# A post-norm transformer layer: K and V of two chunks of x in eight PSUM banks, and the order of VectorE's work in the second half of the FFN

**Trace summary.** One profiled execution on the slowest core, in us unless ns is written; L12 is line 12 of the kernel. 1 busy time (PEld: TensorE's weight loads), 2 busy tenths in 40 slices (PEclk: granted clock), 3 DMA queues, 4 the chain that ended last, 5 costly groups with the idle time before them and its releaser, 6 DMA issues.

```text
span 1352.9 us, 18654 instructions; the slowest of 8 cores (1347.6 to 1352.9 us)
## 1 busy us (share of the span) xinstructions
PE 1272.3 (94%) x6824; PEld 615.9 (46%) x6824; DVE 849.3 (63%) x1215; ACT 443.1 (33%) x545; POOL 80.0 (6%) x150
## 2 busy tenths in 40 slices
PE   4999999998987999999999999999999999999996
PEld 1444455555554444444444444444444444444442
DVE  0222477776787364877676766667795397675853
ACT  0031477776778556320223232321010400000014
POOL 4000000000001000100000000000001000000000
PEclk9999999999999999999999999999999999999998
DMA  9999999999979897995767777774452855444416
GB/s 151 178 253 290 305 282 287 292 268 272 288 273 340 260 346 280 323 340 181 282 229 265 293 252 270 248 265 179 164 195 90 306 187 179 154 145 138 148 54 250
DMA packets 47474, 321.52 MB, mean 238 GB/s; under 512 B 5264, under 2 KB 5520, under 8 KB 11536
## 3 DMA queue, kind: packets, MB, share of 16 engines
q1 hardware_dynamic: 26352, 188.12, 41.2%
q0 software_dynamic: 21024, 132.13, 32.2%
HBM read 324.42 MB, written 16.78 MB: 252 GB/s over the span
## 4 chain that ended last, share of the span: by engine, by line
PE 78%; DVE 8%; DMA 6%; issue 4%; ACT 2%; POOL 1%; DVEq 0%; SPq 0%; ACTq 0%; POOLq 0%
PE ps L894 41%; PE ps L1091 21%; PE ps L413 5%; DMA X<-xT 4%; PE ps L369 3%; PE ps L353 3%; PE ps L473 2%; DMA ST<-w_sb 2%; ACT PT L487 2%; PE ps L514 2%; DVE XR L536 2%; DVE PT L496 1%; DVE QT L423 1%; DVE BNS L547 1%; DVE ACC L319 1%
## 5 line engine op out<-in xcount | busy, mean ns | idle before, releaser
L894 PE MATMUL ps<-XT,QNL 128*128 128x512 bf16 x2144 | 463.1, 379 | 0.0
L894 PEld LDWEIGHTS ps<-XT,QNL 128*128 128x128 bf16 x2144 | 209.8, 98 | 252.7
L1091 PE MATMUL ps<-W2Q,G 128*128 128x512 bf16 x1376 | 298.4, 379 | 5.6 <-DVE X L1098 4.7
L1091 PEld LDWEIGHTS ps<-W2Q,G 128*128 128x128 bf16 x1376 | 134.3, 98 | 169.6 <-issue 8.8
L487 ACT ACTIVATE PT<-ps 128x768 bf16<-128x768 f32 (+3 forms) x176 | 148.7, 867 | 102.9 <-PE ps L473 100.1
L588 DVE SCALAR_TENSOR_TENSOR QNL<-ST,SM,QNL 128x1024 bf16<-128x1024 f32 x134 | 172.1, 1285 | 14.3 <-DVE QNL L586 0.5
L907 ACT ACTIVATE SIL<-ps,SM 128x512 f32<-128x512 f32 x58 | 39.8, 687 | 333.7 <-PE ps L894 333.7
L413 PE MATMUL ps<-X,WQ 128*128 128x512 bf16 x512 | 131.1, 381 | 5.0 <-DVE QT L423 4.2
L588 DVE SCALAR_TENSOR_TENSOR W2Q<-W2F,SM,W2Q 128x1024 bf16<-128x1024 f32 x88 | 110.9, 1260 | 9.2
L917 DVE SCALAR_TENSOR_TENSOR G<-ps,SM,SIL 128x512 bf16<-128x512 f32 x58 | 43.1, 749 | 110.1 <-PE ps L894 110.1
L316 ACT ACTIVATE ST<-ST 128x1024 f32<-128x1024 f32 (+1 forms) x71 | 92.8, 1308 | 55.3 <-DMA ST<-w_sb 55.2
(11 more groups left out here) (72 smaller groups left out, 807.6 us busy)
## 6 DMA issues: line engine op xcount, KB each, us to landing
ST<-w_sb SPq DMA_DIRECT2D x167, 1024.0 KB, 8.7
W2F<-w_sb POOLq DMA_DIRECT2D x80, 1024.0 KB, 7.2
X<-xT POOLq DMA_DIRECT2D x16, 512.0 KB, 50.9
WQ<-wq_sb POOLq DMA_DIRECT2D x16, 512.0 KB, 12.1
XR<-xq POOLq DMA_DIRECT2D x8, 1024.0 KB, 33.4
x1spill<-XR POOLq DMA_DIRECT2D x8, 1024.0 KB, 14.9
out<-X SPq DMA_DIRECT2D x7, 1024.0 KB, 3.9
W2F<-w_sb POOLq DMA_DIRECT2D x8, 768.0 KB, 6.0
```

The lines of the kernel that those rows point to most:

```text
L894: t = put("pe", lambda e, ec=ec: e.matmul(bank(b), qn(k)[:, ec * 128:(ec + 1) * 128], XT[:, ec * 1024 + hf * 512:ec * 1024 + (hf + 1) * 51 ...
L1091: return put("pe", lambda e: e.matmul(bank(t), G[hc][:, t * 128:(t + 1) * 128], W2Q[j % 5][:, hl * 512:(hl + 1) * 512], start=(hc == 0), s ...
```

**Timings so far.**

| | us |
|---|---|
| median of 3 runs | 1358.9 (1357.72 to 1359.15) |
| the profiled execution, its time | 1354.55 |
| its span on the slowest core | 1352.9 |
| TensorE busy | 1272.3 (94%) |
| VectorE busy | 849.3 (63%) |
| ScalarE busy | 443.1 (33%) |

**Task.**

```python
def _L0_attn_ref(x, Wq, bq, Wk, bk, Wv, bv):      # x [4, 2048, 2048], H 16, G 4, D 128
    q = jnp.einsum('bse,hed->bhsd', x, Wq) + bq[None, :, None, :]
    kg = jnp.einsum('bse,ged->bgsd', x, Wk) + bk[None, :, None, :]
    vg = jnp.einsum('bse,ged->bgsd', x, Wv) + bv[None, :, None, :]
    ...
    scores = jnp.einsum('bhqd,bhkd->bhqk', q, k) * (1.0 / np.sqrt(d))
    scores = jnp.where(causal[None, None, :, :], -jnp.inf, scores)
    attn = jax.nn.softmax(scores, axis=-1)
    out = jnp.einsum('bhqk,bhkd->bhqd', attn, v)
    ...
def _L0_ffn_ref(x, w1, w3, w2):                   # ternary_quant: clip(round(w / s), -1, 1) * s, s = mean |w|
    w1q, w3q, w2q = ternary_quant(w1), ternary_quant(w3), ternary_quant(w2)
    g = _silu(x @ w1q.T) * (x @ w3q.T)            # hidden 5461
    return g @ w2q.T

x = _layernorm(x + _L0_attn_ref(x, ...), axis=-1)
x = _layernorm(x + _L0_ffn_ref(x, ...), axis=-1)
```

**Change tried.** K of chunks 2 and 3 is computed together, in eight banks, block of E by block of E, as the blocks of Wk, X2 and X3 arrive in that order; Wk lies in memory by blocks of E. The last four blocks go bank by bank. V of both chunks follows, in eight banks, by quarters of Wv. Chunks 0 and 1 are done as before. The first load of a w1 tile now waits for X0, which is loaded third. In the second half of the FFN the eight evacuations of a block come ahead of the statistics, which for the first three blocks stand behind the quantization of the tiles to come; at the last block each tile is finished at once and tile 7 is scaled and stored in four pieces.

```diff
--- before.py
+++ after.py
@@ -124,7 +124,7 @@
     d_xT = nc.dram_tensor("xT", [4, 128, 8192], F32, kind="ExternalInput").ap()
     d_xq = nc.dram_tensor("xq", [8, 128, EE], F32, kind="ExternalInput").ap()
     d_wq = nc.dram_tensor("wq_sb", [HH, 128, 2048], F32, kind="ExternalInput").ap()
-    d_wk = nc.dram_tensor("wk_sb", [GG, 128, 2048], F32, kind="ExternalInput").ap()
+    d_wk = nc.dram_tensor("wk_sb", [128, 8192], F32, kind="ExternalInput").ap()
     d_wv = nc.dram_tensor("wv_sb", [128, 8192], F32, kind="ExternalInput").ap()
     d_w1 = nc.dram_tensor("w1_sb", [NHC, 128, 2048], F32, kind="ExternalInput").ap()
     d_w3 = nc.dram_tensor("w3_sb", [NHC, 128, 2048], F32, kind="ExternalInput").ap()
@@ -142,7 +142,7 @@
 
 
     X = [at("X%d" % c, (R0, R0 + 16384, R1, R1 + 16384)[c], 8192, BF16) for c in range(4)]
-    WK = [at("WK%d" % g, R1 + 32768 + g * 4096, 2048, BF16) for g in range(GG)]
+    WK = at("WK", R1 + 32768, 8192, BF16)
     WV = at("WV", R1 + 49152, 8192, BF16)
     XR = [at("XR%d" % s, R1 + s * 8192, 2048, F32) for s in range(8)]
     KT = [at("KT%d" % g, R2 + g * 4096, 2048, BF16) for g in range(GG)]
@@ -214,23 +214,23 @@
         t_cf = dma("sp", CFT[:], d_cf, "cf")
         t_cb = dma("sp", CB[:], d_cb, "cb")
         t_bv = dma("sp", BV[:], d_bv, "bv")
-        CHUNKS = (2, 3, 0, 1)
-        t_wk, t_wv, t_x = [None] * GG, [None] * 2, [[None] * 4 for _ in range(4)]
-
-        def load_x(c):
+
+
+        ROWS = [(0, 1), (1, 2)] + [(r, r + 2) for r in range(2, NEC, 2)]
+        t_xk, t_wv, t_x = [None] * NEC, [None] * 4, [[None] * 4 for _ in range(2)]
+        for n, (r0, r1) in enumerate(ROWS):
+            cols = slice(r0 * 512, r1 * 512)
+            for dst, src in ((WK, d_wk), (X[2], d_xT[2]), (X[3], d_xT[3])):
+                t = dma("pool", dst[:, cols], src[:, cols], "xk%d" % n)
+            for r in range(r0, r1):
+                t_xk[r] = t
+        for qu in range(4):
+            t_wv[qu] = dma("pool", WV[:, qu * 2048:(qu + 1) * 2048],
+                           d_wv[:, qu * 2048:(qu + 1) * 2048], "wv%d" % qu)
+        for c in range(2):
             for qu in range(4):
                 t_x[c][qu] = dma("pool", X[c][:, qu * 2048:(qu + 1) * 2048],
                                  d_xT[c][:, qu * 2048:(qu + 1) * 2048], "x%d%d" % (c, qu))
-
-        t_wk[0] = dma("pool", WK[0][:], d_wk[0], "wk0")
-        load_x(CHUNKS[0])
-        for g in range(1, GG):
-            t_wk[g] = dma("pool", WK[g][:], d_wk[g], "wk%d" % g)
-        for hf in range(2):
-            t_wv[hf] = dma("pool", WV[:, hf * 4096:(hf + 1) * 4096],
-                           d_wv[:, hf * 4096:(hf + 1) * 4096], "wv%d" % hf)
-        for c in CHUNKS[1:]:
-            load_x(c)
         t_wq = [None] * HH
         q_done = [None] * HH
 
@@ -284,7 +284,7 @@
                 sp_at[0] += 1
                 w, r = ab_tile[i] if kind == "a" else WT[i]
                 t = dma("sp", ST[s][:], (d_w1 if w == "w1" else d_w3)[r], "st%d" % s,
-                        slot_free[s] + (t_x[3] if kind == "a" and i == 0 else []))
+                        slot_free[s] + (t_x[0] if kind == "a" and i == 0 else []))
                 slot_free[s] = None
                 if kind == "a":
                     t_ab[i], ab_slot[i] = t, s
@@ -341,62 +341,72 @@
 
 
         bfree = [[] for _ in range(8)]
+        t_kend, t_vend = [None] * 4, [None] * 4
+
+        def k_mm(b, c, g, ec):
+            return put("pe", lambda e: e.matmul(
+                bank(b), WK[:, ec * 512 + g * 128:ec * 512 + (g + 1) * 128],
+                X[c][:, ec * 512:(ec + 1) * 512], start=(ec == 0), stop=(ec == NEC - 1)),
+                (bfree[b] if ec == 0 else []) + [t_xk[ec] if c > 1 else t_x[c][ec // 4]],
+                sig=(ec == NEC - 1))
+
+        def k_out(b, c, g, t):
+            t_kend[c] = t
+            t = put("dve", lambda e: e.tensor_scalar(
+                KT[g][:, c * 512:(c + 1) * 512], bank(b), CFT[:, C_BK + g:C_BK + g + 1], CSM,
+                ALU.add, ALU.mult), [t, t_cf])
+            bfree[b] = [t]
+
+        def v_mm(b, c, tt, ec):
+            return put("pe", lambda e: e.matmul(
+                bank(b), X[c][:, ec * 512 + tt * 128:ec * 512 + (tt + 1) * 128],
+                WV[:, ec * 512:(ec + 1) * 512], start=(ec == 0), stop=(ec == NEC - 1)),
+                (bfree[b] if ec == 0 else []) + [t_wv[ec // 4]], sig=(ec == NEC - 1))
+
+        def v_out(b, c, tt, t):
+            t_vend[c] = t
+            kb = c * 4 + tt
+            t = put("dve", lambda e: e.tensor_tensor(
+                vt4[:, kb * 4:kb * 4 + 4, 0:128],
+                bank(b).rearrange("p (g d) -> p g d", g=4),
+                BV[:].rearrange("p (g d) -> p g d", g=4), ALU.add), [t, t_bv])
+            bfree[b] = [t]
+            return t
+
+
+        CG = [(c, g) for c in (2, 3) for g in range(GG)]
+        for ec in range(NEC - 4):
+            for g in range(GG):
+                for c in (2, 3):
+                    k_mm(CG.index((c, g)), c, g, ec)
+        for b, (c, g) in enumerate(CG):
+            for ec in range(NEC - 4, NEC):
+                t = k_mm(b, c, g, ec)
+            k_out(b, c, g, t)
+        t_o = [None] * 8
+        for qu in range(4):
+            for b, (c, tt) in enumerate(CG):
+                for ec in range(qu * 4, qu * 4 + 4):
+                    t = v_mm(b, c, tt, ec)
+                if qu == 3:
+                    t_o[b] = v_out(b, c, tt, t)
+        for b in range(8):
+            put("dve", lambda e, b=b: e.tensor_scalar(
+                vo4[:, b * 4:b * 4 + 4, 0:129], vt4[:, (8 + b) * 4:(9 + b) * 4, 0:129],
+                CFT[:, C_OTH + b:C_OTH + b + 1], None, ALU.mult), [t_o[b], t_ones])
+
         u = 0
-        kv_done = []
-        t_kend, t_vend = [None] * 4, [None] * 4
-        for c in CHUNKS:
+        for c in range(2):
             for g in range(GG):
-                b = u % 8
+                for ec in range(NEC):
+                    t = k_mm(u % 8, c, g, ec)
+                k_out(u % 8, c, g, t)
                 u += 1
-                p.wait("pe", bfree[b] + [t_wk[g]])
+            for tt in range(4):
                 for ec in range(NEC):
-                    t = put("pe", lambda e, b=b, g=g, c=c, ec=ec: e.matmul(
-                        bank(b), WK[g][:, ec * 128:(ec + 1) * 128], X[c][:, ec * 512:(ec + 1) * 512],
-                        start=(ec == 0), stop=(ec == NEC - 1)),
-                        [t_x[c][ec // 4]], sig=(ec == NEC - 1))
-                t_kend[c] = t
-                t = put("dve", lambda e, b=b, g=g, c=c: e.tensor_scalar(
-                    KT[g][:, c * 512:(c + 1) * 512], bank(b), CFT[:, C_BK + g:C_BK + g + 1], CSM,
-                    ALU.add, ALU.mult), [t, t_cf])
-                bfree[b] = [t]
-            bs = [(u + tt) % 8 for tt in range(4)]
-            u += 4
-            t_pv = [None] * 4
-
-            def v_mm(tt, ecs):
-                b = bs[tt]
-                for ec in ecs:
-                    t_pv[tt] = put("pe", lambda e, b=b, c=c, tt=tt, ec=ec: e.matmul(
-                        bank(b), X[c][:, ec * 512 + tt * 128:ec * 512 + (tt + 1) * 128],
-                        WV[:, ec * 512:(ec + 1) * 512],
-                        start=(ec == 0), stop=(ec == NEC - 1)),
-                        (bfree[b] if ec == 0 else []) + [t_wv[ec // 8]], sig=(ec == NEC - 1))
-
-            def v_out(tt):
-                kb = c * 4 + tt
-                t = put("dve", lambda e, b=bs[tt], kb=kb: e.tensor_tensor(
-                    vt4[:, kb * 4:kb * 4 + 4, 0:128],
-                    bank(b).rearrange("p (g d) -> p g d", g=4),
-                    BV[:].rearrange("p (g d) -> p g d", g=4), ALU.add), [t_pv[tt], t_bv])
-                bfree[bs[tt]] = [t]
-                if kb >= 8:
-                    t = put("dve", lambda e, kb=kb: e.tensor_scalar(
-                        vo4[:, (kb - 8) * 4:(kb - 7) * 4, 0:129], vt4[:, kb * 4:kb * 4 + 4, 0:129],
-                        CFT[:, C_OTH + kb - 8:C_OTH + kb - 7], None, ALU.mult), [t, t_ones])
-                return t
-
-            if c == CHUNKS[0]:
-
-                for tt in range(4):
-                    v_mm(tt, range(8))
-                for tt in range(4):
-                    v_mm(tt, range(8, NEC))
-            else:
-                for tt in range(4):
-                    v_mm(tt, range(NEC))
-            for tt in range(4):
-                kv_done = [v_out(tt)]
-            t_vend[c] = t_pv[3]
+                    t = v_mm(u % 8, c, tt, ec)
+                kv_done = [v_out(u % 8, c, tt, t)]
+                u += 1
         for _ in range(PRE):
             drain(abs_go("act", 1))
 
@@ -1098,8 +1108,11 @@
             tok = put("dve", lambda e: e.scalar_tensor_tensor(
                 xs, bank(t), col(SM, S_NS + 2), xs, ALU.mult, ALU.add), [t_bank[t], t_x1[t]])
             bfree[t] = [tok]
+            return tok
+
+        def x2_stats(c, t, tok):
             return put("dve", lambda e: e.bn_stats(
```

(30 more changed lines are left out.)

**Outcome.** New time over old: 0.997, so close to no change.

The kernel takes 1354.9 us (median of 20 runs) where the one before takes 1358.9 us (20 runs). The ratio is 0.997, with a 95% interval of 0.9963 to 0.9977. That is faster by 4 us, a third of the 11 us that were forecast, and the forecast range of 1341 to 1358 us holds it. The ratio leaves out one execution of each kernel (1568.4 and 1453.4 us) in a slower state of the chip, which strikes any kernel.

A forecast was written before the change was run, and what follows sets the result against it. It took the K and V projections at the start (bound by transfers, later TensorE) and the program's end behind the last matmul to carry the sum: 1358.9 - 9 + 5 - 3 - 4 = 1348 us, range 1341 to 1358.

The forecast's parts named there:

- the start's own term, 9 us gained: K and V projections at the start: less early idle time, so they end near 131 us, 9 us sooner.
- 12.6 MB take 37 us, with the slow first 10 us about 42 us: Start: time to load the 12 MiB of float32 that K's matmuls follow, at 336 GB/s of source.
- The 29 matmuls behind the last row take 6 us.: K and V projections: 29 matmuls after the last row take 6 us, the other 384 take 83 us.
- 2 us for packets half as long: Give-back: 2 us taken off the gain because the new transfers' packets are half as long.
- if short packets cost a fifth of the rate: Rival: K ends 8 us later, starved weight tiles hold attention 10 us, 1363 us in all; slower was given 0.08.
- I take back 3 us there: Attention: 3 us given back, as weight tiles start 4 MiB or 12 us later while attention starts sooner.
- 3 us of it go: FFN: of TensorE's 4.7 us wait for evacuations, 3 us go with the statistics out of the way.
- 4 us less: End of the program: tile 6 leaves about 4 us sooner and tile 7 in four pieces, saving 4 us.

**Why the prediction was right in direction and wrong in size.**

The forecast was 1348 us, made of 9 us gained in the K and V projections, 5 us taken back for short packets and in attention, 3 us gained at the evacuations and 4 us at the end. Measured were 1354.9 us against 1358.9, ratio 0.997 (0.9963 to 0.9977). The direction is right only because the end of the program gave more than the start cost; for the start itself the direction was wrong.

**The main cause.** The change is the sum of a gain of about 10 us in the second half of the FFN and a loss of about 6 us at the start. With the FFN part put on the kernel before alone, the ratio is 0.9928 (0.9908 to 0.9948), 9.8 us faster; the whole change has 0.997. The start loses because x and Wk are now read in pieces of 2 and 4 KB out of rows that lie 32 KB apart in memory. The last row that K needs then lands at 55.4 us, and the projections end 8.6 us later than before (median over the cores, 146.8 against 138.2 us). With only the source laid out so that the pieces lie next to each other, the last row lands at 46.2 us, the projections end at 138.4 us and the ratio is 0.9942; with pieces of four blocks of E, which are reads of 8 KB, they end at 135.1 us and the ratio is 0.9927.

The 8.6 us are from one profiled execution of each kernel, and that of the kernel before ran 4.4 us below its median; the 6 us are the difference of two ratios and good to about 3 us. The change was measured in one series and its variants in a second, each against the kernel before, which took 1358.9 us in the first and 1354.4 us in the second.

**The failed step: the start's own term, 9 us gained, and in it "12.6 MB take 37 us, with the slow first 10 us about 42 us".** I took the rate of the old transfers (168 GB/s written) for new ones that differ in shape. From 20 to 40 us they moved 138 GB/s (core 3), and the 16 DMA engines, which before had ended a piece within 1.7 us of each other (core 3), came to be 16 us apart, while K's last row waits for the slowest of them. Even where the rate holds, with pieces of four blocks, the last row lands at 44.7 us and not at 42. That the same 12 MiB were there at 44.6 to 46.1 us before (cores 3 and 2), in the trace that I had, would have said so. The miss is 16.1 us (projections over at 131 us forecast, at 147.1 us found on core 3). Of it 2.7 us are of this kind (44.7 - 42); 9.2 us are the wide rows (55.4 us, and 46.2 us with the pieces laid next to each other); 1.5 us are left between that and the longer pieces (46.2 - 44.7); and 2.7 us are the next point (8.7 - 6).

**"The 29 matmuls behind the last row take 6 us."** There were 30, and they took 8.7 us. At the pace of the stretch that follows (64 in 13.8 us) they would have taken 6.5 us. The rest is the clock:

```profile
50.00:60.00 10.00, 4.77 (x13) 1.59 (x13) 1.50 (x2) 0.00 (x0) 0.00 (x0) 0.51 1.06 171
```

From 50 to 60 us the granted clock was 0.51 on average on that core, near the lower of its two levels, 1.2 GHz; from 50.0 to 55.4 us TensorE had done one matmul. With pieces of four blocks 32 matmuls took 7.1 us at a clock of 1.00. But with the same pieces issued in halves the last row landed just as soon (43.4 us), TensorE had waited no longer (20.3 against 21.8 us), and 32 matmuls took 8.7 us at 0.81. So a wait for data can cost some of the work behind it besides its own length; in which cases it does, these runs don't show.

**"2 us for packets half as long".** Right that the new transfers would cost something, wrong in the mechanism, and too small by about 9 us (55.4 - 44.7 = 10.7 us at the last row). A packet of 2 KB takes 204 ns when its source lies near and one of 4 KB 399 ns, so length alone costs 2%.

**The rival, "if short packets cost a fifth of the rate".** I had named it as the strongest way to the other side, with K 8 us later than forecast, 10 us lost in attention to starved weight tiles, and 1363 us in all. Its condition came true: the rate fell by a fifth (173 GB/s before and 138 GB/s after, from 20 to 40 us), though the reads' shape in memory is the cause and not the packets. The start did gain nothing. The weight tiles were starved too: from 125 to 240 us ScalarE waited 8.6 to 14.4 us for them on each of the 8 cores, and at most 1.8 us before. But that cost no time that shows: from the end of the projections to the first half of the FFN both kernels take 432 us. This, and the larger gain in the FFN, is why 1363 us did not come.

The Trainium skill, page "DMA: Bandwidth & Descriptors", section "Latency and other measured facts", has a row on strides of large powers of two in memory. It is for copies with rows of 16 KiB, begins at a stride of 512 KiB with 207 GB/s where the full rate is 214, and explains the loss, as an inference, by streams that fall on the same channels. The trace here shows a loss already at 32 KB, where the rate of 4 KB reads is 138 against 170 GB/s with the pieces next to each other; but with reads of 8 KB at the same stride it is 169 GB/s, so the length of the read matters too. Whether the cause is the same, and why the engines drift apart, is left open.

**"I take back 3 us there", in attention.** No run isolates this, and it is not shown. With pieces of four blocks the projections end 2.5 us before those of the kernel with the FFN part alone (135.1 against 137.6 us), and the ratios are the same (0.9927 and 0.9928, each good to 0.2%). From there to the first half of the FFN the new order with longer pieces, with these in halves, or with the near source takes 431.1 to 433.3 us, and the old order 429.9 us. But the old order took 432.1 us in the first series, so a difference of 1 to 3 us is hardly more than the scatter. What the traces do show is the cause that I had named: the first weight tile is taken up at 81 to 82 us with the pieces of four blocks and at 69 to 71 us with the old order, since the loads wait for the third chunk of x and not the second, and from 125 to 240 us ScalarE waits 5.4 to 6.7 us for these tiles and at most 1.0 us with the old order:

```profile
ACT ST L316 <- DMA ST<-w_sb: 5.7, 2, 3.9
```

(Core 3, pieces of four blocks; us in total, times, longest us.) Even a well-fed new start brought no gain that these runs could show.

**"3 us of it go" at the evacuations, "4 us less" at the end.** Right; the first was put too low and the second a little too high. The wait for evacuations (4.7 us before) vanished, and the stretch up to the last matmul shrank from 303.7 to 298.0 us. Behind it 14.1 us became 10.8 us. Together 9 us by the profiles, where 7 were forecast.

**What to carry to other kernels.**

Cutting a load finer so that work can start sooner changes the shape of its reads; price it by a row with that read length and stride, or lay the source out so that each transfer reads one stretch. When pieces must land in order, look at the slowest of the 16 DMA engines: once they drift apart, those ahead fetch what isn't needed yet. A gain ahead of a stage that is nearly full of transfers (a share of 0.96 at 260 to 320 us here) may be spent there; this case suggests that and doesn't show it, so count the bytes due by the end of the next stage, and not only the idle time removed.

**What the hardware showed that I had not expected.**

- Reads of 4 KB at a stride of 32 KB: 138 GB/s written (bfloat16), with engines 16 us apart after 13 MiB; at a stride of 4 KB 170 GB/s and 3 us apart; reads of 8 KB at 32 KB 169 GB/s and 2 us (core 3 in each).
- The drift doesn't heal while the queue is full: in the changed kernel the engines are still 18 us apart (62.8 to 80.4 us) on a quarter of X0, although its packets are long again.
- The DMA engines look as busy at the low rate as at the high one. The two rows are from 20 to 40 us, the kernel before on core 2 and the changed one on core 3, with the DMA share and GB/s at their ends. The busy share alone doesn't show such a loss; packets and GB/s in the same window do.

```profile
20.00:40.00 20.00, 17.30 (x60) 6.48 (x61) 2.71 (x4) 0.00 (x0) 0.00 (x0) 1.00 1.05 173
20.00:40.00 20.00, 12.61 (x51) 4.96 (x49) 0.00 (x0) 0.00 (x0) 3.86 (x8) 0.90 1.05 138
```
